# The router computed in token order, between the transposes of q and k, in a fused transformer block on one core

## The chip, the cores and the metric

The kernel runs on one core of a Trainium2 chip. The metric is the device time of one execution in microseconds (us). The kernel before took 1601.39 us as the median of three runs (1600.25 to 1601.83).

## The reference

The input is 32 images (3 x 224 x 224) and 32 texts (128 x 192). Each image is cut in 196 patches, each patch becomes a row of 192 numbers, a class row goes in front and the text rows behind: 325 tokens of width 192 per batch element. Then comes one transformer block, all in fp32:

```python
h = concat([cls, patches @ W_lin.T + b_lin, txt])          # (32, 325, 192)
h = h + attention(layernorm(h))      # 12 heads of 16, RMS norm and rotary on q and k, causal
h = h + ffn(layernorm(h))

def ffn(x):                          # 1 shared and 3 routed experts, inner width 384
    shared_out = expert(x, shared_gate, shared_up, shared_down)
    routing_probs = sigmoid(x @ router_w + routing_bias)    # 3 numbers per token
    scores, indices = top_k(routing_probs, 2)
    scores = scores / scores.sum(-1)
    # each token adds its two chosen experts, weighted by scores
```

The change touches the line with `routing_probs` and the order of the work around it.

## The kernel before, in words

**Tiles.** The tokens of a batch element, 325 and one column of padding, are three token tiles of 128, 128 and 70 columns. Activations that feed a matmul lie transposed, with features on partitions and tokens along the columns. `xt2` holds the second norm's output in this form: three blocks of 64 features, each in a high part and a rest (the fp32 value is split in two fp32r values, which TensorE multiplies in one pass each; plain fp32 takes two passes). The high part comes from a ScalarE copy out of PSUM (`keep_high`, L842 and after), the rest from a VectorE subtraction (`norm2_low`, which calls `keep_low`, L1167).

**Stages.** The work is a software pipeline written out by hand. `turn(i, at, N, D, T, L, A, F)` (L694 for TensorE, and one of the same name for each engine) holds one step: the feed-forward network of batch element i-1 (b3), the attention of element i (b2), and the norm, q, k and v of element i+1 (b1). N is the number of image tiles embedded in the turn. `turns` (L307) runs a first turn with N = 1, a loop of 6 turns with N = 2, a loop of turns with N = 1 and a few last ones with N = 0. There is no scheduler: each engine has its own list of instructions, takes them in order, and waits on semaphores (`wait_ge`).

**A turn on TensorE.** First twelve units: `unit(k)` computes the gate and up products of one 128-wide slice of an expert (18 matmuls; gate on rows 0 to 63 of the array, up on rows 64 to 127), and behind each unit `score(k)` computes one part of the attention scores for b2. Both halves of the array work at a time. Then the values, the projections, the down products (`down(e, t)`, expert e, token tile t), the transposes of the second norm (`norm2_turn`), and at the end the transposes of q and k of b1 in six groups, `first_groups` for groups 0 and 1 and `qk_turn(n)` for the others, and `router(b2)`. The next turn begins with `unit(0)`.

**The router.** `router(b)` (six matmuls, 4 weight columns, 326 moving columns) writes the logits transposed, 4 partitions by 326 columns, in PSUM bank 0. ScalarE takes exp of minus the sum of logit and bias, with the bias per partition (L943), into `route_e`. Behind `unit(0)` of the next turn `route_turn` turns it back to token order with three small products against the identity, in bank 7. VectorE adds 1 (`route_sum`, L1269), takes the reciprocal, and picks two of three experts (`route_pick`) between its gate and up work for units 0 and 1.

**VectorE at the end of a turn.** It runs `low_part` of the three tiles, `sum_up(5)`, then `norm2_low(0)`, `keep_k(0)`, `norm2_low(1)`, `norm2_low(2)`, `keep_k(1)`, `keep_k(2)`; the next turn begins with `sum_up(6)` and `sum_up(7)` of the element before (three instructions). `keep_k(g)` (L1239) copies a turned group of k out of PSUM to `kt`. ScalarE copies the q groups likewise to `qt` (L844).

**Transfers.** `kt` and `qt` are needed twice, on both halves of the partitions. `double_group` on the SP queue sends copies as soon as `keep_k` has signalled (L374 and L375: two transfers of `kt` for each pair of heads). `score(0)` waits until the three transfers of pair 0 have landed (`qk_doubled`, 48). Ahead of these on the same queue are the transfers that load the hidden rows of the next batch (L361 to L364).

**Who frees whom around the change.** `down(3, 2)` waits for `summed` 6 (`sum_up(5)`), since it writes over that sum's bank. Groups of q and k are turned in banks 6, 7, 2, 3, 6, 7: group 3 waits for the first rest of the second norm, group 4 for the q copy of group 0, group 5 for `keep_k(0)`. `unit(0)` writes banks 2 and 3 and waits for the copies of groups 2 and 3. `unit(1)` writes banks 4 and 5 and waits for all eight sums. `score(0)` writes banks 0 and 1 and waits for the router's exp, which reads bank 0. `unit(k)` from k = 3 waits for `up(k-3)` on VectorE (`h_ready` k-2).

Of the kernel before, what the change touches and what calls it, by code (L numbers as in the profile page):

```python
# [28 lines left out]
P = 128  # L29
# [42 lines left out]
XT_BANK, YT_BANK, EMBED_BANK, ROUTER_BANK, ROUTE_BANK, PROJ_BANK = 6, 4, 2, 0, 7, 0  # L72
# [25 lines left out]
def build(nc, kept_rows, xp, x_first, txt, w_tok, bias, w_a, w_b, w_ffn, w_route, w_down, b_router, rot_cos, rot_sin,  # L98
          mask, identity, out):
    with ExitStack() as ctx:  # L100
# [12 lines left out]
        router_bias = sb("router_bias", [R_COLS, 1])  # L113
# [41 lines left out]
        route_e = sb("route_e", [P, TILES * P])  # L155
# [57 lines left out]
        route_turned = signal("route_turned", 1)  # L213
# [36 lines left out]
        route_seen = signal("route_seen", 1)  # L250
        gate_used = signal("gate_used", UNITS)
# [186 lines left out]
        def _(pe):  # L438
# [53 lines left out]
            def unit(k, b, at, D, A):  # L492

                if k == 0:
                    pe.wait_ge(xt2_hi.sem, xt2_hi.at(b, BLOCKS))
                    pe.wait_ge(xt2_lo.sem, xt2_lo.at(b, BLOCKS))
                    if D:
                        pe.wait_ge(rows_added.sem, rows_added.at(at, 0))
                    else:
                        pe.wait_ge(summed.sem, summed.at(b - 1, SUMS - 1))  # L500
                    if A:
                        pe.wait_ge(qt_kept.sem, qt_kept.at(b + 1, 2))
                        pe.wait_ge(kt_kept.sem, kt_kept.at(b + 1, 2))
                elif k == 1:
                    if later(b):
                        pe.wait_ge(summed.sem, summed.at(b - 1, SUMS))
                elif k == 2:
                    if A:
                        pe.wait_ge(qt_kept.sem, qt_kept.at(b + 1, GROUPS))
                    pe.wait_ge(route_seen.sem, route_seen.at(b, 1))  # L510
                else:
                    pe.wait_ge(h_ready.sem, h_ready.at(b, k - 2))
                for j in range(BLOCKS):
                    for w, x in ((0, 0), (0, 1), (1, 0)):
                        first, last = j + w + x == 0, j == BLOCKS - 1 and w == 1
                        mm(ps[:, GATE[k % 3], 0:COLS], wf[0:H, k, j, w, :], xt2[0:H, j, x, :], first, last)
                        done = mm(ps[:, UP[k % 3], 0:COLS], wf[H:P, k, j, w, :], xt2[H:P, j, x, :], first, last)
                done.then_inc(unit_done.sem, 1)

            def score(n, b, F):  # L520

                p = n // 2
                if n == UNITS - 1:
                    pe.wait_ge(h_ready.sem, h_ready.at(b - 1, UNITS - 2))
                elif n:
                    pe.wait_ge(exp_done.sem, exp_done.at(b, n))
                elif F:
                    pe.wait_ge(route_exp.sem, route_exp.at(b - 1, 1))
                if n % 2 == 0:
                    pe.wait_ge(qk_doubled[p].sem, qk_doubled[p].at(b, 48))  # L530
                score_products(n, LAST_SCORE_BANK if n == UNITS - 1 else 0)
# [132 lines left out]

            def router(b):

                pe.wait_ge(xt2_hi.sem, xt2_hi.at(b, BLOCKS))
                pe.wait_ge(xt2_lo.sem, xt2_lo.at(b, BLOCKS))
                for j in range(BLOCKS):
                    for x in range(2):  # L670
                        last = mm(ps[0:R_COLS, ROUTER_BANK, 0:COLS], wr[:, j, :], xt2[:, j, x, :],
                                  j + x == 0, j + x == BLOCKS)
                last.then_inc(router_done.sem, 1)

            def route_turn(b, A):

                pe.wait_ge(route_exp.sem, route_exp.at(b, 1))
                if A:
                    pe.wait_ge(kt_kept.sem, kt_kept.at(b + 1, GROUPS))
                for t in range(TILES):  # L680
                    last = mm(ps[:, ROUTE_BANK, t * P:t * P + R_COLS], route_e[0:H, t * P:(t + 1) * P], ident[0:H, 0:R_COLS],
                              True, True)
                last.then_inc(route_turned.sem, 1)
# [13 lines left out]
            def turn(i, at, N, D, T, L, A, F):  # L697
                b0, b1, b2, b3 = i + 2, i + 1, i, i - 1
                for k in range(UNITS):
                    if F:  # L700
                        unit(k, b3, at, D, A)
                        if k == 0:
                            route_turn(b3, A)
                    if A and k < UNITS - 1:
                        score(k, b2, F)
                    if A and k == UNITS - 2:
                        score(UNITS - 1, b2, F)
# [42 lines left out]
                if L:  # L750
                    pe.wait_ge(summed.sem, summed.at(b3, 5))
                    down(3, 0, b3)
                    down(3, 1, b3)
                    first_groups(b1)
                    pe.wait_ge(summed.sem, summed.at(b3, 6))
                    down(3, 2, b3)
                    for n in range(2, 2 * GROUPS):
                        qk_turn(n, b1, at, N)
                if not L:
                    pe.wait_ge(summed.sem, summed.at(b3, 6))  # L760
                    down(3, 2, b3)
                if A:
                    router(b2)
# [78 lines left out]
        def _(act):  # L842
# [27 lines left out]

            def keep_high(h, dst, bank, turned, b, done):
# [4 lines left out]
            def turn(i, at, N, D, T, L, A, F):  # L876
# [64 lines left out]
                if A:  # L941
                    act.wait_ge(router_done.sem, router_done.at(b2, 1))
                    nc.scalar.activation(route_e[0:R_COLS, 0:COLS], ps[0:R_COLS, ROUTER_BANK, 0:COLS], ACT.Exp, scale=-1.0,  # L943
                                         bias=router_bias[:, 0:1]).then_inc(route_exp.sem, 1)
# [107 lines left out]
            for j in range(BLOCKS):  # L1052
                keep_high(j, xt2[:, j, 0, :], N2_BANK[j], n2_turned, 0, xt2_hi)
            act.wait_ge(router_done.sem, router_done.at(0, 1))
            act.wait_ge(s_halve, 1)
            nc.scalar.activation(route_e[0:R_COLS, 0:COLS], ps[0:R_COLS, ROUTER_BANK, 0:COLS], ACT.Exp, scale=-1.0,
                                 bias=router_bias[:, 0:1]).then_inc(route_exp.sem, 1)
# [49 lines left out]
        def _(dve):  # L1107
# [156 lines left out]

            def route_sum(b):

                dve.wait_ge(route_turned.sem, route_turned.at(b, 1))
                e = shaped(ps[:], [[P, TILES], [1, EXPERTS]], ROUTE_BANK * 512)
                v.tensor_scalar(route[:, 1], e, 1.0, None, ALU.add).then_inc(route_seen.sem, 1)  # L1269

            def route_pick(n, b):
# [4 lines left out]
                if n == 0:  # L1276
                    dve.wait_ge(route_seen.sem, route_seen.at(b, 1))
# [23 lines left out]
            def turn(i, at, N, D, T, L, A, F):  # L1301
# [64 lines left out]
                if L:  # L1366
                    norm2_low(0, b2)
                    keep_k(0, b1, KEEP_BANK)
                    norm2_low(1, b2)
                    norm2_low(2, b2)  # L1370
                    keep_k(1, b1, KEEP_BANK)
                    keep_k(2, b1, KEEP_BANK)
                else:
# [5 lines left out]
                    sum_up(6, b3, L)  # L1379

# [19 lines left out]
            v.memset(route_e[:], 0.0)  # L1400
# [12 lines left out]
            v.tensor_scalar(router_bias[:], router_bias[:], -1.0, None, ALU.mult)  # L1413
# [54 lines left out]
            v.tensor_scalar(w_down_s[:], w_down_s[:], 0.5, None, ALU.mult).then_inc(s_halve, 1)  # L1468
            turns(dve, turn)
# [70 lines left out]
```

## Time and profile before

| what | us |
|---|---|
| median of three runs | 1601.39 |
| the profiled execution | 1601.79 |
| its span, first to last instruction | 1599.7 |
| TensorE busy (PE) | 1578.5 |
| its weight loads busy (PEld) | 1477.6 |
| VectorE busy (DVE) | 1198.6 |
| ScalarE busy (ACT) | 880.3 |
| GpSimd busy (POOL) | 406.9 |

PE is TensorE's matmul stream, PEld its weight loads, which overlap it. A matmul's record reaches past the start of the next, since they are pipelined, so the cost of one in a stream is read from the distance of starts. DVE, ACT and POOL have much idle time, which costs nothing as long as TensorE does not wait for them. A turn lasts 47.5 to 49.5 us. In names, buffer numbers are left out: `ps` is all of PSUM, `xt` stands for `xt` and `xt2`, `h` for the hidden rows. L440 and L443 are helpers through which nearly every matmul and transpose goes, so the operands tell them apart.

### The profile page before, as it was taken

To read this page: it belongs to the slowest core of one execution; us is meant where nothing else is said; L and a number is where in the kernel's file an instruction comes from. 1 tells how busy PE (TensorE), PEld (TensorE's weight loads), DVE (VectorE), ACT (ScalarE), POOL (GpSimd) and SP (SyncE) were. 2 spreads that over 40 slices of the span, in tenths; PEclk is the share of its full clock that TensorE was granted. 3 is DMA by queue.
4 is the path that set the end of the run, shared out by engine and by line. 5 is a ranking of instruction groups with operands and counts; after the bars stand their busy time and mean duration, and the time that the engine had idled before them with its cause. 6 is when DMAs were issued, how large, how long until landed. Compare 5 with 4: busy or idle time off the path is not lost.

```text
span 1599.7 us, 46494 instructions
## 1 busy us (share of the span) xinstructions
PE 1578.5 (99%) x16632; PEld 1477.6 (92%) x16632; DVE 1198.6 (75%) x3387; ACT 880.3 (55%) x1896; POOL 406.9 (25%) x647
## 2 busy tenths in 40 slices
PE   7999999999999999999999999999999999999999
PEld 7799999999999999999999999999999999998988
DVE  6777787777877777877777877777877778877765
ACT  4456545565555566555566555566555566555542
POOL 1232321323212323212323212323212323212320
PEclk9899999999999999999999999999999999999999
DMA  7311211112111111111111111111111111110000
GB/s 246 106 53 62 70 50 48 51 60 70 60 39 39 46 50 57 55 39 39 46 50 57 57 37 40 45 50 57 57 37 40 46 50 57 57 37 33 34 33 14
DMA packets 75382, 86.81 MB, mean 54 GB/s; under 512 B 12720, under 2 KB 64328, under 8 KB 75208
## 3 DMA queue, kind: packets, MB, share of 16 engines
q1 hardware_dynamic: 65192, 66.85, 12.3%
q10 hardware_dynamic: 10144, 19.34, 3.7%
q8 instruction: 30, 0.49, 0.1%
q14 instruction: 16, 0.13, 0.0%
HBM read 32.44 MB, written 12.51 MB: 28 GB/s over the span
## 4 chain that ended last, share of the span: by engine, by line
PE 91%; DMA 4%; DVE 3%; SPq 1%; issue 1%; ACT 0%; POOL 0%; DVEq 0%
PE ps L440 83%; PE ps L443 6%; DMA kt<-kt 3%; PE ps L648 2%; DVE kt L1239 1%; DMA h<-in_txt 1%; DVE o L1136 1%; SPq L374 0%; DVE rotated L1227 0%; DVE xt L1167 0%; DVE qk_split L1232 0%; DVE stats L1156 0%; DVE rotated L1199 0%; POOL rstd L1083 0%; DVE h L1260 0%
## 5 line engine op out<-in xcount | busy, mean ns | idle before, releaser
L440 PE MATMUL ps<-xt,wf 64*128 64x326 f32 x6912 | 594.6, 315 | 0.1
L440 PEld LDWEIGHTS ps<-xt,wf 64*128 64x128 f32 x6912 | 534.2, 186 | 10.6 <-ACT qt L844 6.1
L440 PE MATMUL ps<-w_down_s,ht 128*128 128x192 f32 (+1 forms) x2304 | 414.8, 329 | 0.0
L440 PEld LDWEIGHTS ps<-w_down_s,ht 128*128 128x128 f32 (+1 forms) x2304 | 350.8, 174 | 15.0 <-issue 0.2
L1113 DVE SCALAR_TENSOR_TENSOR gated<-tanh_g,ps 128x326 f32<-128x326 f32 x384 | 188.6, 491 | 140.7 <-ACT tanh_g L858 140.3
L858 ACT ACTIVATE tanh_g<-ps 128x326 f32<-128x326 f32 x384 | 170.7, 444 | 176.3 <-PE ps L440 174.0
L869 ACT ACTIVATE probs<-ps 128x792 f32<-128x792 f32 (+1 forms) x384 | 251.6, 666 | 23.2 <-PE ps L440 23.2
L1072 POOL TENSOR_TENSOR probs<-probs,causal 128x512 f32<-128x512 f32 x192 | 228.4, 1189 | 108.0 <-ACT probs L869 108.0
L851 ACT ACTIVATE rows<-h,rstd 128x192 f32<-128x192 f32 (+2 forms) x279 | 148.3, 565 | 194.1 <-POOL rstd L1083 191.6
L1066 POOL TENSOR_TENSOR probs<-probs,causal 69x140 f32<-69x140 f32 x192 | 89.1, 464 | 476.2 <-ACT probs L869 476.2
L1119 DVE TENSOR_TENSOR ht<-gated,ps 128x326 f32<-128x326 f32 x384 | 190.0, 495 | 13.2
L1167 DVE TENSOR_TENSOR xt<-ps,xt 128x326 fp32r<-128x326 f32 x224 | 100.9, 486 | 82.0 <-ACT xt L844 82.0
L440 PE MATMUL ps<-wa_hi,xt 128*128 128x288 f32 (+3 forms) x576 | 160.8, 299 | 0.0
L1077 POOL TENSOR_TENSOR rstd<-mean_var,power 128x3 f32<-128x3 f32 x64 | 12.3, 193 | 555.0 <-DVE mean_var L1161 555.0
L440 PE MATMUL ps<-qt,kt 64*128 64x326 f32 (+2 forms) x1152 | 138.8, 268 | 4.4 <-DMA kt<-kt 3.7
L844 ACT ACTIVATE rotated<-ps 128x384 f32<-128x384 f32 x96 | 47.3, 493 | 157.0 <-PE ps L440 157.0
L440 PE MATMUL ps<-wb,xt 128*128 128x288 f32 (+3 forms) x576 | 117.5, 285 | 0.0
L440 PEld LDWEIGHTS ps<-qt,kt 64*128 64x128 f32 (+1 forms) x1152 | 102.9, 169 | 13.8 <-DMA kt<-kt 3.7
L1136 DVE SCALAR_TENSOR_TENSOR o<-ps,route,o 128x192 f32<-128x192 f32 (+1 forms) x288 | 104.4, 407 | 8.9 <-PE ps L440 8.0
L440 PE MATMUL ps<-probs,v_ones 128*32 128x198 f32 (+2 forms) x2304 | 105.4, 336 | 0.0
L440 PEld LDWEIGHTS ps<-probs,v_ones 128*32 128x32 f32 (+1 forms) x2304 | 63.6, 111 | 43.0 <-ACT probs L869 5.4
L440 PEld LDWEIGHTS ps<-wa_hi,xt 128*128 128x128 f32 (+1 forms) x576 | 99.7, 173 | 0.9
(108 smaller groups left out, 2003.4 us busy)
## 6 DMA issues: line engine op xcount, KB each, us to landing
kt<-kt SPq DMA_DIRECT2D x384, 40.8 KB, 1.9
x_s<-in_xp ACTq DMA_DIRECT2D x36, 384.0 KB, 3.1
qt<-qt SPq DMA_DIRECT2D x130, 81.5 KB, 2.0
residual<-h SPq DMA_DIRECT2D x31, 288.0 KB, 2.4
out<-o SPq DMA_DIRECT2D x32, 192.0 KB
qt<-qt ACTq DMA_DIRECT2D x62, 81.5 KB, 2.0
kept_rows<-embed_rows SPq DMA_DIRECT2D x40, 96.0 KB, 1.7
h<-kept_rows SPq DMA_DIRECT2D x30, 95.2 KB
```

The costliest lines, as they stand in the source:

```text
L440: return nc.tensor.matmul(dst, lhs, rhs, start=first, stop=last)
L443: return nc.tensor.transpose(dst, src, ident[0:n, 0:n])
L844: return nc.scalar.activation(dst, src, ACT.Copy)
L851: return nc.scalar.activation(dst, src, ACT.Identity, bias=coef[:, 3, t:t + 1], scale=coef[:, 0, t:t + 1])
L858: nc.scalar.activation(tanh_g[:, k % 2, :], ps[:, GATE[k % 3], 0:COLS], ACT.Tanh, scale=0.5).then_inc(tanh_done.sem, 1)
L869: nc.scalar.activation(dst, src, ACT.Exp, scale=ATTN_SCALE / ROOT_GAIN ** 2).then_inc(exp_done.sem, 1)
L1066: nc.gpsimd.tensor_tensor(d, d, shaped(causal[0:REAL2], [[0, 2], [1, COLS2]]), ALU.mult).then_inc(masked.sem, 1)
L1072: nc.gpsimd.tensor_tensor(d, d, shaped(causal[:], [[0, 2], [0, 2], [1, P]]), ALU.mult).then_inc(masked.sem, 1)
L1113: v.scalar_tensor_tensor(out=gated[:, k % 2, :], in0=tanh_g[:, k % 2, :], scalar=1.0, in1=ps[:, GATE[k % 3], 0:COLS], op0=ALU.add, op1=ALU ...
L1119: v.tensor_tensor(ht[:, k, :], gated[:, k % 2, :], ps[:, UP[k % 3], 0:COLS], ALU.mult).then_inc(h_ready.sem, 1)
L1136: last = v.scalar_tensor_tensor(out=o[0:c, t, :], in0=d, scalar=route[0:c, 6, t, e - 1:e], in1=o[0:c, t, :], op0=ALU.mult, op1=ALU.add)
L1167: v.tensor_tensor(dst, ps[:, bank, 0:COLS], f32(hi), ALU.subtract).then_inc(low.sem, 1)
```

## The change

The logits are computed with `xt2` as the stationary operand, one token tile at a time, so that they come out in token order (tokens on partitions, 4 columns per tile, in bank 0) and need no turning back. Each tile takes six matmuls with 4 moving columns: 18 in place of 6, and `route_turn` with its three products is gone. The three tiles stand between the last groups of transposes; group 2 moves ahead of `down(3, 2)`. VectorE adds the bias (`route_logits`, behind `keep_k(2)`), ScalarE takes exp of minus that (9 columns per partition), VectorE adds 1 in SBUF. On VectorE the three `norm2_low` all stand ahead of `keep_k(0)`. `score(0)` waits for `route_logits` in place of the exp. The bias comes as 128 x 4 numbers in place of 4 x 1.

```diff
-        router_bias = sb("router_bias", [R_COLS, 1])
+        router_bias = sb("router_bias", [P, R_COLS])
-        route_e = sb("route_e", [P, TILES * P])
...
@@ unit(k), k == 2
                     if A:
                         pe.wait_ge(qt_kept.sem, qt_kept.at(b + 1, GROUPS))
-                    pe.wait_ge(route_seen.sem, route_seen.at(b, 1))
+                        pe.wait_ge(kt_kept.sem, kt_kept.at(b + 1, GROUPS))
@@ score(n), n == 0
                 elif F:
-                    pe.wait_ge(route_exp.sem, route_exp.at(b - 1, 1))
+                    pe.wait_ge(route_seen.sem, route_seen.at(b - 1, 1))
@@ TensorE
-            def router(b):
-
-                pe.wait_ge(xt2_hi.sem, xt2_hi.at(b, BLOCKS))
-                pe.wait_ge(xt2_lo.sem, xt2_lo.at(b, BLOCKS))
+            def router_tile(t, b):
+
+                if t == 0:
+                    pe.wait_ge(xt2_hi.sem, xt2_hi.at(b, BLOCKS))
+                    pe.wait_ge(xt2_lo.sem, xt2_lo.at(b, BLOCKS))
                 for j in range(BLOCKS):
                     for x in range(2):
-                        last = mm(ps[0:R_COLS, ROUTER_BANK, 0:COLS], wr[:, j, :], xt2[:, j, x, :],
-                                  j + x == 0, j + x == BLOCKS)
-                last.then_inc(router_done.sem, 1)
-
-            def route_turn(b, A):
-
-                pe.wait_ge(route_exp.sem, route_exp.at(b, 1))
-                if A:
-                    pe.wait_ge(kt_kept.sem, kt_kept.at(b + 1, GROUPS))
+                        last = mm(ps[0:TILE_COLS[t], ROUTER_BANK, t * R_COLS:(t + 1) * R_COLS],
+                                  xt2[:, j, x, tile_cols(t)], wr[:, j, :], j + x == 0, j + x == BLOCKS)
+                if t == TILES - 1:
+                    last.then_inc(router_done.sem, 1)
+
+            def router(b):
+
                 for t in range(TILES):
-                    last = mm(ps[:, ROUTE_BANK, t * P:t * P + R_COLS], route_e[0:H, t * P:(t + 1) * P], ident[0:H, 0:R_COLS],
-                              True, True)
-                last.then_inc(route_turned.sem, 1)
+                    router_tile(t, b)
@@ TensorE, turn
                     first_groups(b1)
+                    qk_turn(2, b1, at, N)
                     pe.wait_ge(summed.sem, summed.at(b3, 6))
                     down(3, 2, b3)
-                    for n in range(2, 2 * GROUPS):
+                    for n in range(3, 2 * GROUPS):
+                        if n != 4:
+                            router_tile(n // 2 - 1, b2)
                         qk_turn(n, b1, at, N)
+                    router_tile(TILES - 1, b2)
@@ ScalarE, end of turn
-                    act.wait_ge(router_done.sem, router_done.at(b2, 1))
-                    nc.scalar.activation(route_e[0:R_COLS, 0:COLS], ps[0:R_COLS, ROUTER_BANK, 0:COLS], ACT.Exp, scale=-1.0,
-                                         bias=router_bias[:, 0:1]).then_inc(route_exp.sem, 1)
+                    route_up(b2)
+            def route_up(b):
+
+                act.wait_ge(route_seen.sem, route_seen.at(b, 1))
+                nc.scalar.activation(route[:, 1], route[:, 0], ACT.Exp, scale=-1.0).then_inc(route_exp.sem, 1)
@@ VectorE
+            def route_logits(b):
+
+                dve.wait_ge(router_done.sem, router_done.at(b, 1))
+                logits = shaped(ps[:], [[R_COLS, TILES], [1, EXPERTS]], ROUTER_BANK * 512)
+                v.tensor_tensor(route[:, 0], logits, shaped(router_bias[:], [[0, TILES], [1, EXPERTS]]),
+                                ALU.add).then_inc(route_seen.sem, 1)
+
             def route_sum(b):
 
-                dve.wait_ge(route_turned.sem, route_turned.at(b, 1))
-                e = shaped(ps[:], [[P, TILES], [1, EXPERTS]], ROUTE_BANK * 512)
-                v.tensor_scalar(route[:, 1], e, 1.0, None, ALU.add).then_inc(route_seen.sem, 1)
+                dve.wait_ge(route_exp.sem, route_exp.at(b, 1))
+                v.tensor_scalar(route[:, 1], route[:, 1], 1.0, None, ALU.add).then_inc(route_raised.sem, 1)
@@ VectorE, turn
                 if L:
-                    norm2_low(0, b2)
+                    for j in range(BLOCKS):
+                        norm2_low(j, b2)
                     keep_k(0, b1, KEEP_BANK)
-                    norm2_low(1, b2)
-                    norm2_low(2, b2)
                     keep_k(1, b1, KEEP_BANK)
                     keep_k(2, b1, KEEP_BANK)
+                    route_logits(b2)
```

In the opening the same functions stand for element 0, and clearing `route_e` and the bias times -1 are gone. In the last turn the router's tiles stand behind `down(3, 2)`.

## Rows read from the trace of the kernel before

**Rows 1.** The page: busy time, and the chain that ended last.
```profile
PE 1578.5 (99%) x16632; PEld 1477.6 (92%) x16632; DVE 1198.6 (75%) x3387; ACT 880.3 (55%) x1896; POOL 406.9 (25%) x647
...
PE 91%; DMA 4%; DVE 3%; SPq 1%; issue 1%; ACT 0%; POOL 0%; DVEq 0%
```

**Rows 2.** The waits: who waited for whom, us in total, times, longest.
```profile
PEld ps L440 <- DMA kt<-kt: 3.7, 12, 0.5
```

**Rows 3.** Timeline, a turn with one image tile: start us, us, instruction, count.
```profile
612.26 0.80 PE L648 MATMUL ps<-ident_r,qk_split 128*128 128x128 f32 x6
...
612.92 0.48 DVE L1167 TENSOR_TENSOR xt<-ps,xt 128x326 fp32r<-128x326 f32 x1
...
613.05 1.19 PE L440 MATMUL ps<-w_down_s,ht 128*70 128x192 f32 x6
...
613.32 0.82 DVE L1239 CAST kt<-ps 128x652 fp32r<-128x652 f32 x1
...
613.95 1.25 PE L648 MATMUL ps<-ident_r,qk_split 128*128 128x128 f32 x12
614.07 0.88 DVE L1167 TENSOR_TENSOR xt<-ps,xt 128x326 fp32r<-128x326 f32 x2
...
614.67 0.60 SPq L375 DMA_DIRECT2D kt<-kt  x1
...
615.09 1.06 PE L440 MATMUL ps<-xt,wr 128*4 128x326 f32 x6
...
616.08 1.62 PE L440 MATMUL ps<-xt,wf 64*128 64x326 f32 x18
...
616.36 1.05 DVE L1136 SCALAR_TENSOR_TENSOR o<-ps,route,o 128x192 f32<-128x192 f32 x3
...
617.54 0.72 PE L440 MATMUL ps<-ident,route_e 64*128 64x4 f32 x6
...
618.41 0.45 PE L440 MATMUL ps<-qt,kt 64*128 64x326 f32 x4
...
618.69 1.59 PE L440 MATMUL ps<-xt,wf 64*128 64x326 f32 x18
```

**Rows 4.** Timeline, a turn with two image tiles.
```profile
222.69 0.73 PE L648 MATMUL ps<-ident_r,qk_split 128*128 128x128 f32 x6
...
223.25 1.19 PE L440 MATMUL ps<-w_down_s,ht 128*70 128x192 f32 x6
...
226.23 1.62 PE L440 MATMUL ps<-xt,wf 64*128 64x326 f32 x18
...
228.54 1.44 PE L440 MATMUL ps<-xt,wf 64*128 64x326 f32 x15
...
231.09 1.19 POOL L1072 TENSOR_TENSOR probs<-probs,causal 128x512 f32<-128x512 f32 x1 [0.97 <-ACT probs L869]
...
231.59 0.71 DVE L1291 TENSOR_TENSOR route<-route 128x9 f32<-128x9 f32 x1
```

**Rows 5.** Timeline, products that follow each other, 192 moving columns.
```profile
602.25 0.27 PE L440 MATMUL ps<-wa_lo,xt 128*128 128x192 f32 x1
...
602.36 0.27 PE L440 MATMUL ps<-wa_hi,xt 128*128 128x192 f32 x1
...
603.25 0.25 PE L440 MATMUL ps<-wa_hi,xt 128*70 128x192 f32 x1
...
603.34 0.25 PE L440 MATMUL ps<-wa_lo,xt 128*70 128x192 f32 x1
```

**Rows 6.** Line 375 at 614.67, then at 1525.06 in the last passage.
```profile
DMA to landing us min/median/max: 3.7/3.7/3.7
...
DMA to landing us min/median/max: 1.8/1.8/1.8
```

**Rows 7.** Timeline further on in the turn of rows 3: `up(3)`, then `unit(6)`.
```profile
625.63 0.49 DVE L1119 TENSOR_TENSOR ht<-gated,ps 128x326 f32<-128x326 f32 x1
...
626.40 1.53 PE L440 MATMUL ps<-xt,wf 64*128 64x326 f32 x18
```

More of the change, by code:

```diff
@@ L71 @@
 KEEP_BANK = [6, 7, 2, 3, 6, 7]
-XT_BANK, YT_BANK, EMBED_BANK, ROUTER_BANK, ROUTE_BANK, PROJ_BANK = 6, 4, 2, 0, 7, 0
+XT_BANK, YT_BANK, EMBED_BANK, ROUTER_BANK, PROJ_BANK = 6, 4, 2, 0, 0
 SPLIT_PARTS = len(SPLIT_AT) - 1
@@ L212, in build @@
         router_done = signal("router_done", 1)
-        route_turned = signal("route_turned", 1)
         n1_applied = signal("n1_applied", 1)
@@ L250, in build @@
         route_seen = signal("route_seen", 1)
+        route_raised = signal("route_raised", 1)
         gate_used = signal("gate_used", UNITS)
@@ L701, in turn @@
                         unit(k, b3, at, D, A)
-                        if k == 0:
-                            route_turn(b3, A)
                     if A and k < UNITS - 1:
@@ L761, in turn @@
                     down(3, 2, b3)
-                if A:
-                    router(b2)
+                    if A:
+                        router(b2)
             def start_qk_turn(n, b):
@@ L1053, in _ @@
                 keep_high(j, xt2[:, j, 0, :], N2_BANK[j], n2_turned, 0, xt2_hi)
[L1054 to L1057, printed above, removed]
+            route_up(0)
             turns(act, turn)
@@ L1276, in route_pick @@
                 if n == 0:
-                    dve.wait_ge(route_seen.sem, route_seen.at(b, 1))
+                    dve.wait_ge(route_raised.sem, route_raised.at(b, 1))
                     last = v.reciprocal(route[:, 2], route[:, 1])
@@ L1379, in turn @@
                     sum_up(6, b3, L)
+                    if A:
+                        route_logits(b2)
             def split_ffn(j):
@@ L1399, in _ @@
             v.memset(row_sum[:], 1.0)
-            v.memset(route_e[:], 0.0)
             dve.wait_ge(s_bias, 16)
@@ L1412, in _ @@
             dve.wait_ge(s_const, 16 * 6)
-            v.tensor_scalar(router_bias[:], router_bias[:], -1.0, None, ALU.mult)
             v.tensor_copy(ident_r[:], ident[:]).then_inc(s_halve, 1)
@@ L1468, in _ @@
             v.tensor_scalar(w_down_s[:], w_down_s[:], 0.5, None, ALU.mult).then_inc(s_halve, 1)
+            route_logits(0)
             turns(dve, turn)
@@ L1524 @@
         "w_route": w_route, "w_down": w_down,
-        "b_router": b_router.reshape(R_COLS, 1),
+        "b_router": np.tile(b_router, (P, 1)),
         "rot_cos": rot_cos, "rot_sin": rot_sin, "mask": mask,
```

## The prediction, made before the changed kernel was run

> **What bounds the kernel now.** I read the page first. TensorE is busy for 99% of the span and the chain that ended last lies on it for 91% [rows 1], so a change pays only if it shortens TensorE's work or a wait in it. VectorE is busy for 75% and decides nothing by its sum, only by what it hands over late. Next the waits: those of TensorE inside the turns are few. The largest that touches this change is the wait for the doubling transfers of `kt` (DMA kt<-kt), met 12 times, 3.7 us in all [rows 2]; it is the wait of `score(0)`. Last I read the timeline where one turn passes into the next, once in a turn that embeds one image tile [rows 3] and once in a turn that embeds two [rows 4]. There are 30 such passages, 6 of them in two-tile turns, 24 others. In [rows 3] the order on TensorE is: first six transposes of q and k at 612.26, `down(3, 2)` at 613.05, twelve transposes at 613.95, the router at 615.09, `unit(0)` at 616.08, the router's turn back at 617.54, `score(0)` at 618.41, `unit(1)` at 618.69. All of the change lies in these six microseconds, so its price is a price per turn, times 30.
>
> **What one matmul costs here.** Busy times overlap, so I use distances between starts. The old router streams 326 columns six times: 615.09 to 616.08, 0.99 us with what stands ahead of `unit(0)` [rows 3]. The turn back is six passes (three fp32 products of two) in 0.72 us, each with a load of 128 weight columns and 4 moving columns [rows 3]; the next instruction could have followed some 0.67 after its start. The new router is 18 matmuls with 4 moving columns, in which `xt2` is the stationary side: 128 weight columns for tiles 0 and 1, 70 for tile 2. Products with 128 weight columns and 192 moving ones follow each other at 0.11 us, those with 70 weight columns at 0.09 [rows 5]. The moving columns are the same, so the first spacing is that of the load, the same 0.11 as (0.72 less one drain) in the turn back. So tiles 0 and 1 cost 6 x 0.11 = 0.67 us each. For tile 2 the bounds are 0.09 (moving columns ten times too many) and, by scaling 0.11 with 70/128, 0.06; I take 0.06, as only 4 columns move: 0.37. Together 1.7 us against 0.99 + 0.67 = 1.66 now. The arithmetic is far less, the time is not: the change trades streaming for weight loads.
>
> The Trainium skill says the same in "TensorE: Matmul & The Clock Gate", section "LDWEIGHTS (loading the stationary operand)": a load takes its columns divided by 1.2 in ns, whatever the rows. By it the 18 loads are an estimated 1.63 us; the trace agrees for 128 columns (0.11), and for 70 columns with few moving ones no row here shows it. It speaks against a change that replaces loads of 4 columns by loads of 128.
>
> **The passage step by step, one-tile turn [rows 3].** (1) The third group of transposes moves ahead of `down(3, 2)`. That product now starts 0.79 after the first transposes, in [rows 4] 0.56 after them: 0.23 is a wait for the sum that frees its bank. Three transposes cost 3 x 0.095 = 0.28 (twelve take 613.95 to 615.09), so they fill the wait: `down(3, 2)` at 613.1 and its end at 614.0. This is the one gain without a price. (2) `router_tile(0)` needs all three rests of the second norm. VectorE begins them at 612.92, and in a row they follow at 0.40 (two take 0.88): the last ends at 614.2, TensorE hears of it some 0.1 later. I put the tile at 614.35: TensorE stands for about 0.35, a new wait. (3) Then 0.67 (tile 0), 0.57 (groups 3 and 4), 0.67 (tile 1), 0.28 (group 5), 0.37 (tile 2): 616.9, and `unit(0)` at 616.95 instead of 616.08, +0.87. The old stop ahead of `unit(0)`, for the q copy of group 1, should be gone, since that group is turned earlier; I count it within this. (4) `unit(0)` takes 1.47 (616.08 to the turn back at 617.54), and now `score(0)` follows at once: 618.4. It stood at 618.41, because it waited for the transfer of `kt`. So in this turn the gain of the removed turn back and the loss ahead of `unit(0)` cancel.
>
> **The two-tile turn [rows 4].** First transposes 222.69, `down(3, 2)` at 223.25 without a wait, so the moved group costs its full 0.28 here: 223.53, ends 224.4; the rests of the norm end then too. The tiles and groups take 2.56 as above: `unit(0)` at 227.05 instead of 226.23, `score(0)` at 228.5, `unit(1)` at 228.8. Now the bulk of `unit(1)` starts at 228.54, since the turn back used only half of the array's rows and half of `score(0)` ran beside it. So +0.3 in each turn in which the transfer is not late.
>
> **The transfer.** All rests ahead of `keep_k(0)` move that copy by 0.8: old start 613.3, new 614.15. The second `kt` transfer of pair 0 was issued at 614.67 and landed 3.7 us later, 618.37 [rows 3, 6]; in the last passage, where no next batch is being loaded, the same transfer lands in 1.8 [rows 6]. So what holds it is not its issue but the loads of `h` ahead of it on the queues. Issued at 615.5 it can land at 617.3 at the earliest, and if the loads hold it, at 618.4 as now. Bounds for this edit: 0, and 0.8 where the full 3.7 goes along with the issue. I take 0, as 1.8 is what the transfer itself needs.
>
> **VectorE after the copies.** `keep_k(2)` now waits for group 5 (turned at 616.55): 616.65 to 617.4, then the new addition of the router's bias (nearest row: 0.16 for the old `route_sum`, 0.2 with its distance), then the three sums of e = 3, 1.05 us [rows 3]: 618.65. `unit(1)` needs them at 618.7. They stood ready 1.2 earlier. So this is level: 0 to 0.1 per turn, 0 to 3 us in all; I take 1.0 us. The exponential shrinks from 520 ns over 326 columns to one of nine columns and lies ahead of the first tanh either way: nothing. Memory clearing, bias times -1 and the larger bias load happen once, in the opening: bounds -0.5 and +0.5, I take 0; the last turn changes by less than 0.2.
>
> **Sum.** 12 passages with a late transfer: 0. The other 12 one-tile turns lie between that and the 0.3 of a turn without wait: 12 x 0.2 = 2.4. 6 two-tile turns x 0.3 = 1.8. With the 1.0 above +5.2 us. The profiled execution took 1601.8 (span 1599.7 and 2.1 around it), 0.4 above the median of the runs: 1607.0.
>
> **Rivals.** A, faster: the loads hide. Transposes, which also load 128 columns, follow at 0.095 and less in mid-run; if six products of a tile go at 0.07 or the loads are drawn ahead, the passage is 0.6 shorter and only the transfer's landing bounds `score(0)`. Then the 12 late turns still gain nothing, two-tile turns gain 0.3, the others 0.1: 1601.8 - 3.0 = 1598.8. It decides for the faster side below some 0.09 per matmul. Against it: the turn back itself, at 0.11 with 4 moving columns. B, slower: the copy of k comes late. If the landing goes along with the issue, 24 turns lose 0.8: 1607 + 19 = 1626, less where they had slack, 1622. For it: 3.7 us from issue to landing; against it: 1.8 without loads. C, slower: VectorE's backlog reaches `unit(6)`. That unit needs `up(3)`, which ends at 626.12, 0.28 ahead of it [rows 7]. Between them lies an unbroken line of VectorE work from the gate of unit 0, with one product of nine columns that takes 0.71 beside GpSimd's mask (231.09 for 1.19) and ends with it [rows 4]. Without the turn back `score(1)` and with it this mask come 0.4 earlier relative to the gate, so the line shortens as well and the slack holds. If instead `route_sum`, now from SBUF to SBUF, also waits for GpSimd, up to 0.5 is added: 30 x 0.5 = 15, 1622.
>
> The Trainium skill states in "GPSIMD Engine Reference", section "1. Specifications", that GpSimd shares its SBUF interfaces with VectorE, with contention for instructions that have two SBUF inputs or run in a two-port mode; the 0.71 row agrees for two inputs, and for the second kind no row here shows it.
>
> **How the numbers follow.** Forecast 0.55 (own range 1603 to 1611), A 0.22, B 0.10, C 0.13. No change that can be told is within 0.2%, 1598.2 to 1604.6. Faster 0.12: the better half of A. Same 0.28: the rest of A and the low end of the forecast. Slower 0.60. Range 1599 to 1619: it leaves out the best of A and most of B and C's far end.
>
> **What would show it.** Right: router matmuls 0.11 apart (70 columns: 0.06), `unit(0)` 0.8 to 0.9 later after the first transposes, a TensorE wait for VectorE's `xt` ahead of tile 0, no `route_e`, the wait for `kt` at `score(0)` about as long as before. Wrong: tiles under 0.5 us (A), a wait at `score(0)` of 0.5 and more (B), TensorE waiting for `ht` at a later unit (C).

## The result, and the profile after

| | before | after |
|---|---|---|
| median, us (five runs each, on the same chip) | 1601.83 (1600.25 to 1604.83) | 1619.61 (1618.36 to 1620.42) |
| the profiled execution, us | 1601.79 | 1620.42 |
| its span, us | 1599.7 | 1618.6 |
| mean granted clock of TensorE over the span | 0.996 | 0.987 |

The ratio of the times is 1.0119, with a 95% interval of 1.0101 to 1.0136. The forecast was 1607.0: the direction was right, the loss of 18 us is more than three times the forecast one of 5.

The page of the kernel after, busy time and the chain that ended last (they answer to [rows 1]):

```profile
PE 1599.5 (99%) x16824; PEld 1507.6 (93%) x16824; DVE 1197.3 (74%) x3417; ACT 872.4 (54%) x1896; POOL 406.0 (25%) x647
...
PE 96%; DVE 2%; SPq 1%; DMA 1%; issue 0%; ACT 0%; DVEq 0%
```

TensorE holds still more of the chain (96%, where it was 91%), so no other engine took over. Next the waits that answer to [rows 2]: who waited for whom, us in total, times, longest.

```profile
PEld ps L439 <- DVE o L1134: 2.2, 11, 0.2
...
PE ps L439 <- DMA kt<-kt: 1.1, 1, 1.1
```

Nothing there grows to 18 us either: the late `kt` transfers have nearly gone and the new wait for the sums of e = 3 is small. The time is in the speed of the work, not in a wait.

I measured the 30 passages (the end of one turn and the start of the next) one by one, from the first transposes to `unit(0)` and from there to `unit(6)`, as in [rows 7]. Twenty-one of them went nearly as forecast. This is one, in the turn of [rows 3]; timeline of the kernel after: start us, us, instruction, count.

```profile
623.12 1.07 PE L647 MATMUL ps<-ident_r,qk_split 128*128 128x128 f32 x9
...
623.80 1.29 DVE L1165 TENSOR_TENSOR xt<-ps,xt 128x326 fp32r<-128x326 f32 x3
624.02 1.19 PE L439 MATMUL ps<-w_down_s,ht 128*70 128x192 f32 x6
...
625.24 0.80 PE L439 MATMUL ps<-wr,xt 128*128 128x4 f32 x6
625.90 0.67 PE L647 MATMUL ps<-ident_r,qk_split 128*128 128x128 f32 x6
...
626.40 0.83 PE L439 MATMUL ps<-wr,xt 128*128 128x4 f32 x6
627.09 0.43 PE L647 MATMUL ps<-ident_r,qk_split 128*128 128x128 f32 x3
627.35 0.54 PE L439 MATMUL ps<-wr,xt 128*70 128x4 f32 x6
...
627.82 1.63 PE L439 MATMUL ps<-xt,wf 64*128 64x326 f32 x18
629.28 0.35 PE L439 MATMUL ps<-qt,kt 64*128 64x326 f32 x4
629.65 1.64 PE L439 MATMUL ps<-xt,wf 64*128 64x326 f32 x18
```

`unit(0)` starts 4.70 after the first transposes (623.12 to 627.82), where it was 3.82 before. The same passage of the two-tile turn of [rows 4], in the kernel after, differs from `unit(0)` on:

```profile
229.51 2.34 PE L439 MATMUL ps<-xt,wf 64*128 64x326 f32 x18
230.00 0.16 DVE L1267 TENSOR_TENSOR route<-ps,router_bias 128x9 f32<-128x9 f32 x1
...
231.64 0.54 PE L439 MATMUL ps<-qt,kt 64*128 64x326 f32 x4
231.98 0.62 PE L439 MATMUL ps<-xt,wf 64*128 64x326 f32 x2
```

The same 18 products take 2.13 to `score(0)` (229.51 to 231.64), not 1.46. The stretches around this point give the reason: from:to and length in us, busy time (instructions) of PE, PEld, DVE, ACT and POOL in this order, the granted clock, the DMA share, GB/s. First the kernel after:

```profile
228.50:230.10 1.60, 1.60 (x21) 1.58 (x23) 1.24 (x3) 0.64 (x2) 0.00 (x0) 1.00 0.36 119
230.10:233.50 3.40, 3.40 (x30) 3.37 (x30) 2.23 (x7) 1.38 (x3) 0.37 (x1) 0.50 0.25 87
233.50:235.00 1.50, 1.50 (x23) 1.50 (x23) 1.22 (x10) 0.67 (x2) 0.09 (x1) 0.99 0.17 56
```

Then the same time in the kernel before:

```profile
230.10:233.50 3.40, 3.40 (x50) 3.40 (x48) 3.19 (x15) 2.25 (x5) 1.68 (x3) 1.00 0.28 95
```

For 3.4 us TensorE gets half its clock (1.2 in place of 2.4 GHz). It is busy all the time and issues 30 matmuls where the kernel before issues 50 (48 from 226.80 to 230.20, which is the same place in its turn, also at clock 1.00). The half clock comes right behind the router's narrow products, 0.5 to 1.0 after `unit(0)` starts. There are nine such stretches inside the turns, at 178.9, 230.1, 281.3, 332.5, 383.7, 434.9, 725.1, 1015.2 and 1305.3: in all six two-tile turns and three of the others. The kernel before has none after its opening. In these nine passages `unit(0)` to `unit(6)` takes 10.88, in most of the other 21 it takes 9.55 (9.42 to 9.61), and before it took 9.81 to 10.60.

So the 18.9 us between the two spans divide as follows. The 21 passages at full clock: +18.5 ahead of `unit(0)` and -14.8 behind it, +3.7. The nine others: +15.3, of which 9 x (10.88 - 9.55) = 12.0 is the clock. The rest of the turns -0.8, the opening +0.4, the tail +0.3. Without the clock the change would have cost 6.9.

### The profile page after: what moved, and what is told of

Its sections match the earlier page's. It is cut to its first block, busy times and chain, and to the rows that moved or that the text cites. A ratio compares the mean times of both kernels' runs of the same rounds, so it can differ in the third digit from the quotient of the medians.

```text
span 1618.6 us, 46903 instructions
## 1 busy us (share of the span) xinstructions
PE 1599.5 (99%) x16824; PEld 1507.6 (93%) x16824; DVE 1197.3 (74%) x3417; ACT 872.4 (54%) x1896; POOL 406.0 (25%) x647
## 4 chain that ended last, share of the span: by engine, by line
PE 96%; DVE 2%; SPq 1%; DMA 1%; issue 0%; ACT 0%; DVEq 0%
PE ps L439 87%; PE ps L442 6%; PE ps L647 3%; DMA ht<-in_w_ffn 0%; DMA kt<-kt 0%; DVE rotated L1225 0%; DVE o L1134 0%; DVE stats L1154 0%; DVE qk_split L1230 0%; SPq L333 0%; DVE gated L1111 0%; DVE rotated L1197 0%; SPq L335 0%; DVE ht L1117 0%; ACT rows L849 0%
## 5 line engine op out<-in xcount | busy, mean ns | idle before, releaser
L439 PE MATMUL ps<-xt,wf 64*128 64x326 f32 x6912 | 604.4, 320 | 0.5 <-DVE ht L1117 0.4
L439 PE MATMUL ps<-qt,kt 64*128 64x326 f32 (+2 forms) x1152 | 123.7, 266 | 1.5 <-DMA kt<-kt 1.1
L439 PEld LDWEIGHTS ps<-qt,kt 64*128 64x128 f32 (+1 forms) x1152 | 95.3, 173 | 11.3 <-ACT probs L867 2.4
L1237 DVE CAST kt<-ps 128x652 fp32r<-128x652 f32 x96 | 79.8, 833 | 28.1 <-PE ps L647 28.0
```

The lines of the kernel that those rows point to most:

```text
L439: return nc.tensor.matmul(dst, lhs, rhs, start=first, stop=last)
L1237: v.tensor_copy(kt[:, 2 * g:2 * g + 2, :], twice).then_inc(kt_kept.sem, 1)
```

## Experiments

Theory T (the clock theory of the expectations): the narrow products (18 with 4 moving columns, one behind the other or nearly so) give the array so little to multiply that the clock falls behind them. Rival R1: the longer passage or its order does it, whatever the products' width. Rival R2: the loss lies in transfers and VectorE's order. Times are medians; each ratio is against the kernel before on the same chip, with its 95% interval. The kernel before had 1600.93 in the first group of runs, 1594.79 in the second and 1599.87 in the third, each on another chip.

### The same products with 128 moving columns (e1, e14)

```diff
-   last = mm(ps[0:TILE_COLS[t], ROUTER_BANK, t * R_COLS:(t + 1) * R_COLS],
-             xt2[:, j, x, tile_cols(t)], wr[:, j, :], ...)
+   last = mm(ps[0:TILE_COLS[t], ROUTER_BANK, t * 128:(t + 1) * 128],
+             xt2[:, j, x, tile_cols(t)], shaped(wr[:], [[0, 32], [1, R_COLS]], j * R_COLS), ...)
```

The four columns of `wr` are read 32 times over, and VectorE reads each tile's logits 128 columns apart; all else is the changed kernel.

> The changed kernel, but each of the 18 router matmuls moves 128 columns instead of 4 (the 4 weight columns read 32 times over; the extra results are not read). Clock theory: the 19 us lost are 5 us of work and waits and 13 us from 9 stretches of 3.4 us in which TensorE's granted clock stood at 0.5; the array had little to multiply before each of them. 128 moving columns take 0.053 us at full clock and hide behind a weight load of 0.11, so the passage keeps its length (4.70 us from the first transposes to unit 0 in one-tile turns) and the drops go: about 1606 us, no stretch at 0.5 between 60 us and the end. Rival (work theory): the loss is in the loads and the moved waits, and the slow passages are slow for another reason (a wait, a transfer): more columns can only add, 1620 or more.

Measured: 1610.48 (1606.14 to 1613.98), ratio 1.0050 [1.0031, 1.0068]. Run again beside the changed kernel itself:

> The changed kernel with 128 moving columns in the router, once more beside the changed kernel. Clock theory: no stretch at half clock inside the turns, 9 to 12 us below the changed kernel. Rival: level with it.

Measured: 1610.37 (1607.01 to 1610.58), ratio 1.0063 [1.0042, 1.0084].

> The changed kernel as it is, on the same chip as the three others, for an undisturbed comparison with 128 moving columns. Clock theory: 9 to 12 us above it, with about ten stretches at half clock. Rival (chips differ, not kernels): level with it.

Measured for the changed kernel there: 1618.06 (1612.98 to 1622.00), ratio 1.0106 [1.0068, 1.0143], with nine stretches at half clock again, eight within 0.5 us of the old places, the ninth one turn later (482.2 in place of 434.9). The stretches around `unit(0)` of the two-tile turn, first of e13, then of e1:

```profile
229.60:233.00 3.40, 3.40 (x30) 3.38 (x28) 2.39 (x7) 1.31 (x3) 0.46 (x1) 0.50 0.24 86
```

```profile
227.00:232.00 5.00, 4.95 (x66) 4.68 (x66) 4.11 (x17) 2.36 (x6) 0.46 (x1) 1.00 0.25 86
```

32 times the columns and 8 to 9 us faster: the wide kernel has no such stretch in any turn. The other executions agree: the mean clock is 0.996 or more in all 15 of e1 and e14 (0.995 or more in the kernel before), and 0.985 to 0.992 in the nine of the changed kernel. On the same chip all four times of e13 lie above all five of e14. One tile in it:

```profile
617.21 0.85 PE L440 MATMUL ps<-wr,xt 128*128 128x128 f32 x6
617.90 0.65 PE L648 MATMUL ps<-ident_r,qk_split 128*128 128x128 f32 x6
```

A tile with 128 moving columns takes 0.69, with 4 it took 0.66: the columns cost almost nothing beside the loads, so T's price is the clock alone. The span of e1 is 9.7 over the one before, against the 6.9 that I counted without the clock: 1.4 more in the wider tiles, 3.0 more behind `unit(0)`, 1.6 less in the opening. So 128 columns gave back 12.0 of clock and cost 4.4 in the turns. This leaves 7.6, beside the 7.7 between e13 and e14, and explains why the 9 to 12 and the 1606 of the expectations were too much. Most of the 3.0 lies in three passages of e1 (the first and two of the last three) in which `unit(6)` waits 0.4 for `ht`, which is rival C's mechanism, and in two in which `score(0)` still waits for `kt` (0.2 and 0.1).

### 32 moving columns (e5)

> The changed kernel, each router matmul moving 32 columns instead of 4. Clock theory (drops come where the array multiplies few columns while it loads weights): 18 x 28 more columns are a small part of what a passage moves, so it lies between the kernel with 4 columns (11 stretches at half clock, 1619) and the one with 128 (none in the turns, 1610): some drops stay, 1611 to 1619. Rival (the drops come from the loads themselves, and 128 columns helped only by chance of timing): as many drops as with 4 columns.

Measured: 1611.63 (1607.58 to 1616.94), ratio 1.0113 [1.0076, 1.0150]; the profiled execution has three stretches at half clock inside the turns (808.5, 1098.6, 1388.7). It lies between the two in stretches. Its times are spread wide enough to reach both (mean clock 0.990 to 0.996), and neither of the two ran on this chip, so how the clock depends on the columns is not shown beyond this.

### The narrow products added to the kernel before (e11, e12)

```diff
+   for t in range(TILES):            # behind the last transposes of q and k
+       for j in range(BLOCKS):
+           for x in range(2):
+               mm(ps[0:TILE_COLS[t], ROUTER_BANK, 384:384 + R_MOVE], xt2[:, j, x, tile_cols(t)], ...)
```

The waits for the second norm and the rest of the call are left out in this cut. Here nothing of the change's order or data flow is present; the added products' results are not read. R_MOVE is 4 or 128.

> The kernel before, nothing of the change in it, with 18 added products per passage between the last transposes and the router: xt2 as the stationary side, 4 moving columns, results not read. 1.7 us of TensorE per passage: 30 x 1.7 = 51, less some 3 to 5 since kt's transfer is no longer waited for. Clock theory: the same thin stretch as in the changed kernel, so half-clock stretches also come here: 5 to 13 us above the kernel with 128 added columns. Rival (the drops need the change's order of work): level with it, about 1648.

> As the one before, but each added product moves 128 columns. Both theories: 1.75 us more per passage, no stretch at half clock, about 1648 to 1650. Clock theory: 5 to 13 us below the kernel with 4 added columns, although it multiplies more.

Measured: with 4 columns 1687.38 (1680.11 to 1693.72), ratio 1.0534 [1.0484, 1.0583]; with 128 columns 1649.73 (1645.51 to 1651.06), ratio 1.0306 [1.0272, 1.0339]. The kernel that multiplies less is slower by 37.7, where 5 to 13 was expected. The clock in 3.4 us around `unit(0)` of the turn of [rows 3], with 4, then with 128 columns:

```profile
641.20:644.60 3.40, 3.40 (x24) 2.80 (x21) 0.01 (x1) 0.52 (x1) 0.00 (x0) 0.50 0.25 89
```

```profile
634.00:637.40 3.40, 3.40 (x45) 3.15 (x44) 0.99 (x3) 1.63 (x3) 0.00 (x0) 1.00 0.26 90
```

With 4 columns 22 of the 30 passages have such a stretch, seven of them of 6.8 us; with 128 none has. The 22 take 43.6 us more than the same passages with 128 columns, the other eight 0.3 less: this is all of the 43.1 between the two profiled executions. The medians lie 37.7 apart, since the clock varies between executions (0.966 to 0.976 with 4 columns). The 22 are not spread evenly: none is among the six two-tile turns, although the same 18 products stand in them. R1 has fallen by this: the passage is as long with 128 columns (5.57) and longer than in the changed kernel, at full clock.

### The three tiles in one block (e3)

```diff
                     for n in range(3, 2 * GROUPS):
-                        if n != 4:
-                            router_tile(n // 2 - 1, b2)
                         qk_turn(n, b1, at, N)
-                    router_tile(TILES - 1, b2)
+                    router(b2)
```

> The changed kernel with the three router tiles in one block behind the last transposes. Clock theory: the array has as little to multiply as in the changed kernel, so drops remain, some 5 to 10 of them; the wait of tile 0 for the norm's rests (0.35 us in the 24 one-tile turns) is filled by transposes, minus 8 us at most: 1609 to 1618. Rival (spreading the tiles causes the loss, by the changes between transposes and products): near 1607 with no slow passage.

Measured: 1628.82 (1628.24 to 1634.44), ratio 1.0172 [1.0133, 1.0211]; a miss. Eleven passages have a stretch at half clock, and one more comes in the last turn. And the passage got no shorter, 4.82 where the tiles between the transposes took 4.70. Its timeline, of the turn of [rows 3], shows the reason, in brackets the idle time ahead and its releaser:

```profile
625.41 1.19 PE L439 MATMUL ps<-w_down_s,ht 128*70 128x192 f32 x6
626.31 0.73 PE L647 MATMUL ps<-ident_r,qk_split 128*128 128x128 f32 x6
627.28 0.42 PE L647 MATMUL ps<-ident_r,qk_split 128*128 128x128 f32 x3 [0.23 <-DVE kt L1235]
627.53 1.88 PE L439 MATMUL ps<-wr,xt 128*128 128x4 f32 x18
629.33 1.62 PE L439 MATMUL ps<-xt,wf 64*128 64x326 f32 x18
```

The wait for the rests of the norm is gone, but group 5 waits for `keep_k(0)`, which all rests now stand ahead of. One wait has taken the place of the other, on the same VectorE work. Of the 7.9 by which the profiled span exceeds that of the changed kernel, 3.7 stands ahead of `unit(0)`; most of the rest goes with the three further stretches.

### The order alone, with the old router (e2), and the old order with the new router (e10)

```diff
                     first_groups(b1)
+                    qk_turn(2, b1, at, N)
                     pe.wait_ge(summed.sem, summed.at(b3, 6))
...
-                    norm2_low(0, b2)
-                    keep_k(0, b1, KEEP_BANK)
-                    norm2_low(1, b2)
-                    norm2_low(2, b2)
+                    for j in range(BLOCKS):
+                        norm2_low(j, b2)
+                    keep_k(0, b1, KEEP_BANK)
```

> The kernel before with only the two changes of order: group 2 of the transposes ahead of down(3, 2), and all three norm2_low ahead of keep_k(0). Router and turn back as before. Clock theory: no drop of the clock. Group 2 fills the 0.23 us wait of the one-tile turns, but in 12 of them the transfer of kt holds score(0) anyway: 0 to 3 us faster, 1599 to 1602. Rival (the order is at fault): keep_k(0) 0.8 us later makes kt land later, score(0) waits in most turns: 1610 or more.

Measured: 1603.53 (1599.94 to 1605.67), ratio 1.0009 [0.9992, 1.0026]: no difference that can be told, where 1599 to 1602 was expected. What group 2 saves ahead of `down(3, 2)`, group 5 more than gives back by the same wait for `keep_k(0)`: in one-tile turns `unit(0)` starts 4.01 after the first transposes (3.83 before). Most of that returns behind `unit(0)`, where `score(0)` had been waiting for the transfer. The wait row of e2:

```profile
PE ps L648 <- DVE kt L1240: 5.5, 24, 0.2
```

For e10 the VectorE hunk is undone in the kernel with 128 columns.

> 128 moving columns in the router, but VectorE's order of before: keep_k(0) between the first and the second rest of the norm. Tile 0 then waits for the last rest 0.8 us longer (it ends at 614.95 instead of 614.2 in the frame of the turn of the rows read), so the passage is some 0.75 longer in one-tile turns and 0.75 in two-tile turns: 30 x 0.75 = 22, 1630. The rival, that the order on VectorE gives nothing: 1610.

Measured: 1632.38 (1629.97 to 1635.43), ratio 1.0229 [1.0192, 1.0266]. The wait row of e10:

```profile
PE ps L440 <- DVE xt L1167: 22.3, 31, 0.9
```

Tile 0 now waits for the third rest behind `keep_k(0)`: 22.3 us in 31 waits, 0.7 each, as expected. Rests first is worth nothing to the old router and 22 us to the new one.

### The transfers (e4, e8, e9)

The loads of the next batch's rows (127, 69 rows and two of the text) are split in two each, 112 + 15, 64 + 5, 48 + 11 and 64 + 5 rows, in the kernel before (e4), in the wide kernel (e8), and in the kernel before with the turn back as three 128 x 128 transposes (e9).

```diff
-                sp.dma_start(h0[1:P, 0, :], batch_rows[b - FIRST, 0:P - 1, :]).then_inc(hidden_loaded.sem, 16)
+                sp.dma_start(h0[1:113, 0, :], batch_rows[b - FIRST, 0:112, :]).then_inc(hidden_loaded.sem, 16)
+                sp.dma_start(h0[113:P, 0, :], batch_rows[b - FIRST, 112:P - 1, :]).then_inc(hidden_loaded.sem, 16)
```

> The kernel before with the loads of the next batch's rows cut so that each has 112, 64 or 48 rows and a small remainder (15, 5, 11, 5 rows), instead of 127, 69, 59 and 69. Theory on the transfer: kt's second transfer lands late (3.7 us instead of 1.8) since 768-byte packets of these loads run one after another, some 7 in 0.25 us, until shortly before it lands; split, they end early, score(0) never waits, and the 18 or so one-tile turns that started score(0) later than 2.05 us after unit 0 gain 0.1 to 0.6: 1594 to 1597. Rival (the transfer is late by its own queue): 1601 as before.

Measured: 1595.78 (1594.88 to 1598.39), ratio 0.9965 [0.9949, 0.9981]. The `kt` transfer that answers to the first of [rows 6], in e4:

```profile
DMA to landing us min/median/max: 1.8/1.8/1.8
```

It is 3.7 in the kernel before: the loads ahead of it on the queue held it. Their last packet of 768 bytes (one row of 192 numbers) starts at 616.98 there, 2.3 after the `kt` transfer was issued. In e4 it starts at 613.36, ahead of the issue at 615.78. `unit(0)` to `unit(6)` is 9.81 to 9.93 in every turn, so no `score(0)` waits any more. The Trainium skill, "DMA: Bandwidth & Descriptors", section "Why a DMA increments its semaphore by 16 and not by 1", states that a transfer is spread over the largest number of engines up to 16 that divides its slowest dimension, so 127 rows go through one; the shorter landing agrees, though no run here shows the engines themselves.

> 128 moving columns in the router and the split loads of the next batch's rows. If kt's transfer no longer holds score(0) once the router's tiles are ahead of unit 0, the split gives nothing here: 1609 to 1611. If the transfer still sets score(0), as rival B of the prediction had it, 4 us or more go.

Measured: 1610.79 (1610.66 to 1614.98), ratio 1.0106 [1.0071, 1.0140] to a kernel before that stood at 1594.79 on this chip, so in absolute time as e1 on another chip. The profiles carry the comparison better: without the opening the span of e8 is 10.4 over the one before, that of e1 10.9. The new order hardly depends on the transfer, and gains at most 0.5 from its being early. With e2 (the order alone: level) this leaves nothing of the loss to R2.

> The kernel before with the split loads, and the router's turn back as three transposes of 128 rows (one pass each, 0.095 apart) in place of three fp32 products of two passes at 0.11. With the transfer no longer late, every turn pays the turn back ahead of score(0), some 0.47 us beyond an undisturbed start; three transposes cost 0.28 on the whole array: 0.15 to 0.2 less per turn, 5 us below the split alone (1595.8): 1590 to 1592. Rival: something else, as unit 6 waiting for VectorE, takes it back: 1595.

Measured: 1594.82 (1591.95 to 1598.85), ratio 1.0001 [0.9985, 1.0016]; a miss. The ratio can't be set beside e4's, since the kernel before stood 6 us lower on this chip; the split alone did not run here. In its timeline the turn back is three instructions on the whole array, and `score(0)` stands behind them:

```profile
614.03 1.63 PE L447 MATMUL ps<-xt,wf 64*128 64x326 f32 x18
615.59 0.55 PE L450 MATMUL ps<-ident,route_e 128*128 128x128 f32 x3
616.07 0.45 PE L447 MATMUL ps<-qt,kt 64*128 64x326 f32 x4
```

The six small passes of the old turn back use half of the rows, and `score(0)`, on the other half, begins while they run; in e4 it follows `unit(0)` at 1.72, here at 2.04. So `unit(6)` comes 0.1 later than in e4, and the rest of the turn is 0.08 shorter: a one-tile turn lasts 47.76, in e4 47.73. That cover was worth as much as the passes saved.

## Why the forecast came out as it did

**Cost of a matmul: right at full clock.** Products with 128 weight columns follow at 0.11 whether 4 or 128 columns move. With 70 weight columns they follow at 0.06 to 0.08 (six starts: 4.23, 4.31, 4.38, 4.44, 4.50, 4.57 after the first transposes), as taken, and `unit(0)` comes 0.13 after the last: tile 2 took 0.47, not 0.37. The Trainium skill's "TensorE: Matmul & The Clock Gate", section "LDWEIGHTS (loading the stationary operand)", which prices a load by its columns alone, agrees with both. Rival A (hidden loads) is out: it needed 0.09.

**Steps 1 to 3: right.** Tile 0 starts 2.12 after the first transposes (2.09 forecast), with the new wait of some 0.32 for the rests (0.35; in e3 the next instruction starts at 1.79). The groups and tiles add to 2.58 (2.56), `unit(0)` stands at 4.70 (4.69), in the two-tile turn at 4.35 (4.36). The list of waits doesn't show the wait of tile 0, as the record of `down(3, 2)` reaches up to it; it is read from the starts. What I did not see, since tile 0's wait covers it, is the wait of group 5 for `keep_k(0)`, which e2 and e3 laid open.

**Step 4 and the sum of the turns: nearly.** `score(0)` follows at 1.46 (1.47) and `unit(1)` at 1.83, 0.08 late for the sums, inside the 0 to 0.1. The 21 passages at full clock lost 0.18 each, where 0.1 plus the share of the 1.0 was forecast. Two sizes were off: a turn without a late transfer, such as the one after that of [rows 3], went from 13.75 to 14.25 up to `unit(6)`, 0.50 and not 0.3. And late transfers were more than the 12 of the list of waits: in 18 of the 24 one-tile turns before, `score(0)` starts 2.08 or more after `unit(0)`, where 1.72 is the undisturbed distance. The 16 of them that kept the clock lost 0.09 each.

**The transfer, rival B: rightly put aside.** In the kernel after it is issued 0.84 later after the first transposes and lands 2.6 after that (3.7 before), ahead of `score(0)`. One sign that I gave was wrong, though: the wait for `kt` was to stay about as long, and it is nearly gone (PE 3.7 us in 11 waits before, 1.1 in one after):

```profile
DMA to landing us min/median/max: 2.6/2.6/2.6
```

**Rival C: out, though half of its mechanism is there.** `route_sum`, now SBUF to SBUF, takes 0.31 to 0.41 in the 31 cases in which it runs beside a mask of GpSimd, and ends 0.03 after that mask each time; it takes 0.17 in the one case without. From PSUM it took 0.16 in all 32. `unit(6)` still starts 0.27 after `up(3)`, the slack of [rows 7].

**The step that failed** is the sum itself. "What one matmul costs here" ends with "The arithmetic is far less, the time is not: the change trades streaming for weight loads", and every term that follows is a spacing read at full clock. The clock had no term, and no rival. It cost 9 x 1.33 = 12 us, two thirds of the loss; without it the profiled execution would have taken 1601.8 + 6.9 = 1608.7, 1.7 over the forecast. The fewer multiplications that I put down as neither gain nor loss were the cause. That is shown by e11 against e12 (37.7 us and 22 passages against none, for the moving columns alone) and by e13 against e14 (7.7 us, nine against none). The kernel before has only six such passes in a row, and its clock stays at 1.00 behind them; what 18 do had no row, and so should have stood as an unknown cost with a bound of its own: the passage and what follows at half speed.

The Trainium skill, same page, section "Why this matters for your kernels", ties a drop in mid-kernel to idle gaps between bursts of matmuls, and asks that there be no long ones. Here the one gap of TensorE ahead of a stretch is the 0.3 at tile 0 of one-tile turns, and e1, which has it too, kept its clock. In the two-tile turns tile 0 starts 0.94 after `down(3, 2)`, which by itself takes 0.90, and the clock fell in all six. The measurement decides: narrow products brought the clock down without idle time.

**Open.** Why the clock fell in all two-tile turns and only three of the others is not settled. It is not chance alone: eight of the nine places came back in e13. Nor is it the kind of turn: with the added products (e11) it fell in none of the two-tile turns and in 22 of the 24 others. The narrow products are needed for the drop, as e12 and e14 show, but they don't always bring it, and what else has to be met no run separates. In three runs (the kernel after, e13, e5) the last three stretches come 290.1 apart, every sixth turn, so the position of the passage seems to matter. How few products would do, and what the transposes around them add, was not tested, nor why 32 columns leave three stretches.

## What to carry to other kernels

Exchanging operands so that the small matrix moves turns a streaming product into a row of weight loads: count the loads and not the multiplications, and then ask what the array does meanwhile, for a TensorE that is never idle can still lose its clock behind narrow products. Read the granted clock by stretch, not only its mean (0.987 looked like nothing, and was 12 us); where narrow products can't be avoided, moving more columns for nothing is the cheap test (0.69 in place of 0.66 for six here). Look at the transfers ahead of a late one before moving its issue: splitting four loads was the only version that beat the kernel before (0.9965, on one chip).

## What the runs showed of the hardware

- TensorE at 99% busy fell to half clock for 3.4 us behind 18 products of 4 moving columns, in 9 of 30 passages, and in 22 of 30 where these came on top of the old router (there for 6.8 us in seven). With 128 moving columns it did so in none of the 150 passages of five profiled executions (e1, e8, e10, e12, e14).
- At full clock a product with 128 weight columns takes 0.11 with 4 or with 128 moving columns.
- Six passes on one half of the array's rows let the other half start 0.3 earlier than three passes on the whole of it (1.72 against 2.04 after `unit(0)`); the turns were equally long.
- A VectorE instruction of nine columns with one input, SBUF to SBUF, took 0.31 to 0.41 beside a GpSimd mask and ended 0.03 after it, 31 times; without the mask it took 0.17.
- The kernel before ran at 1600.9, 1599.9 and 1594.8 on three chips; the kernel with 128 columns, which hardly waits for the transfers, at 1610.5, 1610.4 and, with split loads, 1610.8 on the same three in this order.
